# Routing rows sent whole and requested earlier, and the FFN layer's heads turned by DMA as 16-bit halves

### What does this kernel compute?

```python
# second attention: causal, 12 heads of 16, on layernorm(h)
h = h + attn(layernorm(h))
# FFN layer on x = layernorm(h), 4 experts, each takes the 128 tokens of highest probability
probs = softmax(x @ w_router.T)                    # [8, 256, 4]
gate, idx = top_k(swapaxes(probs, 1, 2), 128)
...
hid = masked(y) @ w1.T + b1                        # 768 hidden, then q, k, v
x_attn = softmax(q @ k.T / 4) @ v                  # 12 heads of 16, full
o = concat([gelu(hid[:768]), x_attn]) @ w2.T + b2
z = x + sum over experts of gate * masked(o), its two halves added
```

### What was edited?

- The probabilities of one group of one or two sequences are transposed by TensorE (`choice_rows`), copied by ScalarE to `RW`, and go to DRAM in one transfer of whole rows. Before, each half of each sequence was a transfer of single elements.
- SyncE asks for the row transfers before the input's transposition of its turn, and the broadcast for a sequence is asked for, and its ranks are made, about one step later. The scratch tiles of the ranks go from eight to four.
- In the FFN loop GpSimd splits `ON` into 16-bit parts (`split_heads`), a transposing DMA turns them, and five 16-bit products take the place of two 32-bit ones for each half. The second attention keeps the 32-bit way.
- The small loads of four weights count on the same semaphore as those of the layer norms' weights.

```diff
-        w2o = sb("w2o", [CH, 2, DIM])
+        w2o = sb("w2o", [P, 4, DIM], F16)
...
-        OT = two("OT", [CH, 2, TOKENS])
+        OTh = two("OTh", [P, 4, TOKENS], F16)
...
+        RW = sb("RW", [2 * EXPERTS, TOKENS])
...
-                sp.wait_ge(probs_made, g + 1)
-                for n in range(a, b):
-                    for h in range(HALVES):
-                        sp.dma_start(rows_dram[n, :, h].rearrange("e p -> p e"), PR[:, h, n, :], allow_slow_non_contiguous=True).then_inc(rows_out, 16)
+                sp.wait_ge(rows_copied, g + 1)
+                sp.dma_start(rows_dram[a:b].rearrange("n e h p -> (n e) (h p)"), RW[0:(b - a) * EXPERTS]).then_inc(rows_out, 16)
 
             def rows_to_all(n):
 
-                sp.wait_ge(rows_out, 16 * HALVES * [b for a, b in ROUTE_GROUPS if a <= n < b][0])
+                sp.wait_ge(rows_out, 16 * (1 + [a <= n < b for a, b in ROUTE_GROUPS].index(True)))
                 if n:
-                    sp.wait_ge(ranked, n)
+                    sp.wait_ge(ranked, rank_count(n - 1, EXPERTS - 1))
                 sp.dma_start(w1c_raw[:, 0:TOKENS * EXPERTS], rows_dram[n].rearrange("e h p -> (e h p)").partition_broadcast(P)).then_inc(rows_made, 16)
...
             for n in range(SEQS):
-                transpose_x(B_, b_x_landed, n, n % 2, B_["v"], B_["v"].freed(n))
                 if n == 4:
                     rows_to_dram(0)
                     rows_to_all(0)
                 if n == 6:
                     rows_to_dram(1)
+                if n == 7:
                     rows_to_all(1)
+                transpose_x(B_, b_x_landed, n, n % 2, B_["v"], B_["v"].freed(n))
+
+            def transpose_heads(n, s):
+
+                sp.wait_ge(C_["os"].sem, C_["os"].done(n))
+                if n < 2:
+                    sp.wait_ge(B_["pj"].sem, B_["pj"].done(SEQS - 2 + n))
+                else:
+                    sp.wait_ge(C_["z"].sem, C_["z"].freed(n))
+                sp.wait_ge(o_landed.sem, o_landed.done(n - 1))
+                for h in range(HALVES):
+                    sp.dma_start_transpose(OTh[s][:, :, h * P:(h + 1) * P], OS[s][:, h, :]).then_inc(o_landed.sem, 16)
...
+                if n >= 3:
+                    transpose_heads(n - 3, (n - 3) % 2)
+                if n in (0, 2, 3):
+                    rows_to_dram((2, None, 3, 4)[n])
+                if 1 <= n < SEQS - 1:
+                    rows_to_all(n + 1)
                 if n < 2:
                     transpose_x(C_, c_x_landed, n, n, B_["v"], B_["v"].done(SEQS - 2 + n))
                 else:
                     transpose_x(C_, c_x_landed, n, n % 2, C_["hm"], C_["hm"].freed(n))
                 if n >= 4:
                     store(n - 4, n % 2)
-                if n in (0, 2, 3):
-                    rows_to_dram((2, None, 3, 4)[n])
-                if n + 2 < SEQS:
-                    rows_to_all(n + 2)
             for n in range(SEQS - 4, SEQS):
+                if n < SEQS - 1:
+                    transpose_heads(n + 1, (n + 1) % 2)
...
+            def split_heads(n, s):
+
+                S = C_
+                pool.wait_ge(S["on"].sem, S["on"].done(n))
+                if n >= 2:
+                    pool.wait_ge(o_landed.sem, o_landed.done(n - 2))
+                x, v, src = OS[s], OS[s].rearrange("p a (t c) -> p a t c", t=4), ON[s]
+                nc.gpsimd.tensor_copy(x[:, :, 0:P], src[:, :, 0:P])
+                nc.gpsimd.tensor_copy(v[:, :, 1::2, 0:TAIL], src[:, :, P:DIM].unsqueeze(2).to_broadcast([P, HALVES, 2, TAIL])).then_inc(S["os"].sem, 1)
+                pool.wait_ge(S["os"].sem, S["os"].done(n, 1))
+                nc.gpsimd.tensor_tensor(x[:, :, 2 * P:3 * P], src[:, :, 0:P], x[:, :, 0:P], ALU.subtract)
+                nc.gpsimd.tensor_tensor(x[:, :, P + TAIL:2 * P], src[:, :, P:DIM], x[:, :, P:P + TAIL], ALU.subtract).then_inc(S["os"].sem, 1)
...
+            def choice_copy(g):
+                a, b = ROUTE_GROUPS[g]
+                act.wait_ge(rows_turned, g + 1)
+                if g:
+                    act.wait_ge(rows_out, 16 * g)
+                nc.scalar.copy(RW[0:(b - a) * EXPERTS], bank(0)[0:(b - a) * EXPERTS, 0:TOKENS]).then_inc(rows_copied, 1)
...
-                if 4 <= j <= 7:
-                    rank((j - 4) // 2, 2 * (j % 2))
+                if j in (5, 6, 7, 8):
+                    rank(*((0, 1), (0, 3), (1, 0), (1, 2))[j - 5])
...
             def ranks_heads(j):
 
-                if 4 <= j <= 7:
-                    rank((j - 4) // 2, 2 * (j % 2) + 1)
-                if 8 <= j <= SEQS + 5:
-                    rank(j - 6, 0)
-                    rank(j - 6, 1)
+                if j in (4, 5, 7, 8):
+                    rank(*((0, 0), (0, 2), None, (1, 1), (1, 3))[j - 4])
+                if 9 <= j <= SEQS + 6:
+                    rank(j - 7, 0)
+                    rank(j - 7, 1)
 
             def ranks_scores(j):
 
-                if 8 <= j <= SEQS + 5:
-                    rank(j - 6, 2)
-                    rank(j - 6, 3)
+                if 9 <= j <= SEQS + 6:
+                    rank(j - 7, 2)
+                    rank(j - 7, 3)
...
+            def choice_rows(g):
+                a, b = ROUTE_GROUPS[g]
+                pe.wait_ge(probs_made, g + 1)
+                for h in range(HALVES):
+                    i = nc.tensor.transpose(bank(0)[0:(b - a) * EXPERTS, h * P:(h + 1) * P], PR[:, h, a:b].rearrange("p a b -> p (a b)"), ident[:])
+                i.then_inc(rows_turned, 1)
...
-                    for c in range(2):
-                        i = mm(out, OT[s][:, c, tok], w2o[:, c, :], start=False, stop=(c == 1))
+                    for i_, (kx, kw, K) in enumerate(PASSES):
+                        i = mm(out, OTh[s][0:K, kx, tok], w2o[0:K, kw, :], start=False, stop=(i_ == len(PASSES) - 1))
...
-                    pe.wait_ge(S["o2s"].sem, S["o2s"].done(n))
+                    pe.wait_ge(o_landed.sem, o_landed.done(n))
...
-                if mid:
-                    n, s = mid
-                    pe.wait_ge(S["hf"].sem, S["hf"].done(n))
-                    transposes(bank(6), ON[s], CH, S["on"], n, S["o2"])
```

More of the change, by code:

```diff
@@ L99, in build @@
         idx = sb("idx", [P, SEQS * HALVES], I32)
-        pos = sb("pos", [P, HALVES, DIM])
+        early = sb("early", [P, 5, HALVES, DIM])
+        ln1w, ln1b, pos, ln2w, ln2b = (early[:, i] for i in range(5))
+        later = early[:].rearrange("p a b c -> p (a b c)")
         ident = sb("ident", [P, P])
@@ L116, in build @@
         W12 = sb("W12", [CH + 1, 2, DIM])
[L117 to L120, removed]
         wqkv = sb("wqkv", [P, 4, QKV], F16)
@@ L198, in build @@
         rsum = two("rsum", [P, HALVES, HEADS])
-        OT = two("OT", [CH, 2, TOKENS])
+        OS = [later.bitcast(F16)[:, (6 + 4 * s) * TOKENS:(10 + 4 * s) * TOKENS].rearrange("p (h c) -> p h c", h=HALVES) for s in range(2)]
+        OTh = two("OTh", [P, 4, TOKENS], F16)
+        OT = [t[0:CH].rearrange("p a b -> p (a b)").bitcast(F32).rearrange("p (a b) -> p a b", a=2) for t in OTh]
         h2 = two("h2", [P, HALVES, DIM])
@@ L224, in build @@
         UP = 2.0 ** 60
[L225 to L228, removed]
+        tie = later.bitcast(BF16)[:, 0:HALVES * TOKENS].rearrange("p (h t) -> p h t", h=HALVES)
+        above = [later.bitcast(BF16)[:, (HALVES + i) * TOKENS:(HALVES + i + 1) * TOKENS] for i in range(4)]
         ROWS = w1c_raw[:, 0:TOKENS * EXPERTS].rearrange("p (e t) -> p e t", e=EXPERTS)
+        RW = sb("RW", [2 * EXPERTS, TOKENS])
         rows_dram = nc.dram_tensor("route_rows", (SEQS, EXPERTS, HALVES, P), F32).ap()
@@ L238, in build @@
         ld_idx, ld_pos, ld_const, ld_fold = sem("ld_idx"), sem("ld_pos"), sem("ld_const"), sem("ld_fold")
-        ld_ln, ld_rows, ld_w2 = sem("ld_ln"), sem("ld_rows"), sem("ld_w2")
+        ld_ln, ld_w2 = sem("ld_ln"), sem("ld_w2")
         ld_w1 = sem("ld_w1")
@@ L265, in head_signals @@
                 "rT": 1, "rTs": 1, "s2": chunks2, "exp": chunks2,
-                "o": 1, "or": 1, "ot": 1, "rec": 1, "on": 1, "o2": 1, "o2s": 1,
+                "o": 1, "or": 1, "ot": 1, "rec": 1, "on": 1,
             } | own
@@ L275, in build @@
             "cut": 2, "pj": 1, "h2": 1, "bn3": 1, "ag3": 1, "ve3": 1, "rs3": 3, "x3": 1, "base": 1,
-            "x3T": 1, "x3Ts": 1, "lg": 1, "lgs": 1})
+            "o2": 1, "o2s": 1, "x3T": 1, "x3Ts": 1, "lg": 1, "lgs": 1})
         C_ = head_signals("c", len(FULL), len(FULL), {
-            "gm": 1, "bt": 1, "xm": 1, "hm": 3, "hf": 3, "hl": 3, "z": 1, "zb": 1, "zg": 1, "za": 1})
+            "os": 2, "gm": 1, "bt": 1, "xm": 1, "hm": 3, "hf": 3, "hl": 3, "z": 1, "zb": 1, "zg": 1, "za": 1})
         stored = [sig(f"stored{s}", 8) for s in range(2)]
+        o_landed = sig("o_landed", 32)
         b_x_landed = [sig(f"b_x_landed{s}", 16) for s in range(2)]
@@ L286, in build, with rank_count @@
         sub_made, exp_made, probs_made = sem("sub_made"), sem("exp_made"), sem("probs_made")
```

(100 more changed lines are left out.)

### What does the profiler show before the change?

One profiled execution on the slowest core, in us unless ns is written; L12 is line 12 of the kernel. 1 busy time (PEld: TensorE's weight loads), 2 busy tenths in 40 slices (PEclk: granted clock), 3 DMA queues, 4 the chain that ended last, 5 costly groups with the idle time before them and its releaser, 6 DMA issues.

```text
span 540.2 us, 10781 instructions
## 1 busy us (share of the span) xinstructions
PE 421.3 (78%) x4112; PEld 312.7 (58%) x4112; DVE 334.7 (62%) x774; ACT 261.6 (48%) x405; POOL 231.3 (43%) x391
## 2 busy tenths in 40 slices
PE   0979897874567899479929972877589999999895
PEld 0867786863535665337615560646276776767654
DVE  5006588788765788178647955876557677755601
ACT  0112455555144546426414642494728559477580
POOL 3712144455606146143415737054663353521423
PEclk9979899897678999869959987899989999999989
DMA  4942000000000111100111021202222031120001
GB/s 172 384 159 102 3 0 2 0 0 19 19 2 1 21 22 22 39 12 11 22 40 21 2 25 36 59 2 23 44 43 72 15 75 21 17 35 16 1 16 30
DMA packets 33332, 21.68 MB, mean 40 GB/s; under 512 B 26914, under 2 KB 31108, under 8 KB 32644
## 3 DMA queue, kind: packets, MB, share of 16 engines
q1 hardware_dynamic: 32516, 19.45, 14.0%
q0 software_dynamic: 768, 1.57, 0.8%
HBM read 15.21 MB, written 1.61 MB: 31 GB/s over the span
## 4 chain that ended last, share of the span: by engine, by line
PE 32%; DVE 9%; issue 9%; DMA 7%; ACT 6%; POOL 6%; SPq 3%; POOLq 0%; DVEq 0%; ACTq 0%
PE PS L1285 25%; PE PS L1444 4%; DMA w1c_raw<-route_rows 4%; DMA route_rows<-PR 3%; ACT PT L774 3%; SPq L446 2%; PE PS L1519 2%; PE PS L1315 2%; DVE QS L1068 2%; DVE QS L1103 1%; ACT QT L765 1%; SPq L453 1%; DVE pos L1158 1%; ACT QS L753 1%; POOL PT L601 1%
## 5 line engine op out<-in xcount | busy, mean ns | idle before, releaser
L1103 DVE TENSOR_REDUCE QS<-PS 128x4 f16<-128x1024 f32 (+2 forms) x88 | 100.5, 1178 | 35.7 <-PE PS L1285 34.1
L774 ACT ACTIVATE PT<-PS 128x1024 f32<-128x1024 f32 (+1 forms) x88 | 84.6, 995 | 24.3 <-PE PS L1285 24.3
L1285 PE MATMUL PS<-QT 64*128 64x256 f16 (+1 forms) x768 | 64.1, 266 | 23.4 <-DVE QS L1103 12.3
L1444 PE MATMUL PS<-ident,QS 128*128 128x128 f16 x576 | 41.0, 230 | 34.8 <-DVE QS L1068 31.4
L1285 PEld LDWEIGHTS PS<-QT 64*128 64x128 f16 x768 | 24.8, 95 | 61.4 <-issue 23.3
L1444 PEld LDWEIGHTS PS<-ident,QS 128*128 128x128 f16 x576 | 36.6, 103 | 38.8 <-issue 25.7
L1285 PE MATMUL PS<-PT,VA 128*32 128x256 f32 (+1 forms) x768 | 51.6, 373 | 3.4 <-POOL PT L601 3.0
L524 POOL TENSOR_TENSOR rstd<-rv,half_neg 128x2 f32<-128x2 f32 x24 | 18.2, 757 | 82.0 <-DVE rv L986 81.5
L643 POOL TENSOR_TENSOR fold<-H,fold 128x512 f16<-128x512 f32 x24 | 27.1, 1161 | 55.7 <-ACT H L873 55.7
L601 POOL TENSOR_SCALAR_AFFINE_SELECT PT<-PT 128x1536 f32<-128x1536 f32 x16 | 25.0, 1560 | 39.4 <-ACT PT L774 35.0
L791 ACT COPY OT<-PS 96x512 f32<-96x512 f32 x16 | 9.3, 582 | 65.0 <-PE PS L1315 65.0
(11 more groups left out here) (156 smaller groups left out, 936.5 us busy)
## 6 DMA issues: line engine op xcount, KB each, us to landing
w1c_raw<-route_rows SPq DMA_DIRECT2D x8, 512.0 KB, 4.7
fold<-in_fold_l SPq DMA_DIRECT2D x2, 1158.0 KB
H<-in_w SPq DMA_DIRECT2D x1, 1536.0 KB
out<-h SPq DMA_DIRECT2D x8, 192.0 KB, 2.1
fold<-in_w SPq DMA_DIRECT2D x1, 1344.0 KB, 6.0
fold<-in_fold_r SPq DMA_DIRECT2D x1, 1152.0 KB
w1c_raw<-in_w SPq DMA_DIRECT2D x1, 672.0 KB, 15.1
PT<-in_wqkv SPq DMA_DIRECT2D x1, 576.0 KB
```

What stands on the lines that cost most here:

```text
L774: nc.scalar.activation(dst, pair_view(6 - 2 * (k % 2), nh // 2, w), ACT.Exp, scale=SCALE).then_inc(S["exp"].sem, 1)
L1103: nc.vector.tensor_reduce(dst, pair_view(2 * (k % 2), nh // 2, w), AX.X, ALU.max, negate=True).then_inc(S["max"].sem, 1)
L1285: return nc.tensor.matmul(out, l, r, start=start, stop=stop, skip_group_check=free)
L1444: i = nc.tensor.transpose(dst[:, j * TOKENS + h * P:j * TOKENS + (h + 1) * P], QS[s][:, h, 2 * b:2 * b + 2, :].rearrange("p a b -> p (a b) ...
```

### What were the times without the change?

| | us |
|---|---|
| time, median of 3 runs | 538.65 (537.18 to 544.86) |
| the profiled execution: its time, its span | 542.12, 540.2 |
| busy: TensorE, VectorE, ScalarE, GpSimd | 421.3, 334.7, 261.6, 231.3 |
| granted TensorE clock, mean (of full speed) | 0.916 |
| granted clock at 260 to 290, 320 to 350, 410 to 500 | 0.77, 0.83, 1.00 |
| `w1c_raw<-route_rows`, x8, 512 KB each, issue to landing | 4.7 |
| `xT<-XS`, transposing, x32, issue to landing | 2.5 (two are issued 1.26 apart) |
| late steps in the chain of waits, at the query and key transpositions | 427.19, 449.10, 471.01, 492.92 |
| last copy of heads `OT` in the chain, ScalarE | at 529.50, 0.59 |
| one row copy of 96x512 by ScalarE | 0.58 |

### What happened to the run time?

The edit saved 6.3% of the run time.

The changed kernel takes 508.47 us (median of 10 runs, 503.15 to 508.98). The kernel before took 544.63 us in its ten runs (537.18 to 550.65). The ratio is 0.937, with a 95% interval of 0.933 to 0.942. The profiled executions, one of each kernel, have spans of 498.3 us after and 540.2 us before.

The account below looks back on a forecast made before the run. No engine was taken as full: TensorE bounds late steps, and VectorE's waits for routing rows stop the pipeline. 538.7 - 24.7 - 8 + 3 + 2 + 5 = 516 us; predicted 515, between 502 and 529.

Parts of the forecast that it names:

- That the waits for rows go and that this pays nearly in full: Loops of second attention and FFN: VectorE's waits for broadcast routing rows lie on the chain; nearly all 24.7 us go.
- The size of the waits, 24.7 us: VectorE's three waits for broadcast routing rows in the second attention and FFN loops: 14.0 + 10.7 = 24.7 us.
- the costs, put at 10 us: Added time: 3 us for small row transpositions, 2 us for late steps, 5 us at the end.
- The start from 538.7 us: Time of the kernel before, from which the forecast subtracted its gains and to which it added its costs.
- 1.3 us per step from the heads in 16 bits, 8 us in all: FFN loop, TensorE: ten 16-bit products replace eight 32-bit ones and head transpositions leave; about six steps, 8 us saved.
- 3 us for the small row transpositions: Five small row transpositions, each with a copy of about 0.6 us that TensorE waits for: 3 us at most.
- 2 us for a late input: Late steps: input there at about 443.0, before the projection at 444.9; 2 us allowed for steps where GpSimd's splitting is late.
- The strongest way to the other side: Later ranks, head transpositions queued before the input's: TensorE waits some 6 us in six steps, about 551 us; slower: 0.06.
- 5 us at the end: Last heads: copy and transposition of 0.59 and 0.60 us become split and transfer, 2.2 + 3.8 us unhidden; 5 us more.

### Why was the prediction right, and where its terms missed?

The main cause of the gain is that VectorE no longer stands still for the routing probabilities, and what ended this is the form in which they go to DRAM. Sent as 4-byte pieces, the rows of a group of one sequence let their broadcast be asked for only 9.1 us after the first request, those of a group of two 11.9 us after, and a broadcast asked for right behind such pieces took up to 13 us to land. VectorE stood 35.6 us for the rows, with the pipeline behind it. With whole rows, but the old order of requests, the old steps of the ranks and the old way of the heads, the kernel took 507.1 us, a ratio of 0.935 (0.925 to 0.945) to the kernel before. That is as much as the whole change gives with its 508.5 us, or 0.937.

- **That the waits for rows go and that this pays nearly in full: right.** All four are gone, and the steps around them are 38.8 us shorter. The kernel's time of 508.5 us lies in the range of 502 to 529.
- **The size of the waits, 24.7 us: too small by 10.9 us, the largest miss of a single term.** The forecast took its waits from a stretch that began at 240 us. The first one, 10.9 us, ends at 229.7 us. Over the whole span it is 35.6 us.
- **The total: nearer than its terms, and that is in part luck.** The forecast gain was 23 us, the measured one 36. Four misses partly cancel. The missing wait made the forecast 10.9 us too slow, and the costs, put at 10 us where some 3.4 came, made it 6.6 too slow. The heads, put at 8 us where six steps of 0.59 are 3.5, made it 4.5 too fast. The start from 538.7 us, the median of the first three runs, made it 5.9 too fast, as all ten have 544.6. Together that is 7 us too slow, and 515 against 508.5 is 6.5.
- **Which part of the row change does it: not told apart in the forecast, which named whole rows, earlier requests and later ranks together.** Whole rows alone leave 2.1 us of waits in the old order. The old single elements with early requests and late ranks leave none, but reach only 514.8 us (ratio 0.951, 0.941 to 0.961), since the input's transposition then stands behind them: two steps of 19.8 and 21.1 us instead of 17.6. The two remedies overlap and do not add.
- **1.3 us per step from the heads in 16 bits, 8 us in all: too large.** A late step fell from 21.91 to 21.32 us, 0.59, in the full change and with the heads alone. The forecast added durations that overlap. Four 32-bit products are listed with 0.84 us, but what follows them starts 0.78 us after their start, and behind the five 16-bit ones it starts after 0.51. That is 0.27 us for the first half. For the second half, the stretch with the head transposition, it is 1.12 against 0.81 us, since TensorE then waits 0.24 us for VectorE's copy `QT`.
- **3 us for the small row transpositions: not there.** With the whole row part alone, the three steps that hold the first three of the five (third to fourth, fifth to sixth and seventh to eighth query and key copy) took 54.2 us in sum, before 54.7.
- **2 us for a late input: 0.7 measured.** TensorE waited 3.6 us for the transposed input over the whole span, before 2.9, and all four late steps are 21.32 us, so the shorter slack held. The strongest way to the other side, TensorE waiting 6 us in each of six steps because head transpositions stand ahead of the input's, did not come. With the heads alone the ratio was 1.015 (1.001 to 1.029), but TensorE's waits for the input were 3.4 us there too.
- **5 us at the end: the mechanism is there, the size was 2.7.** This is the end before, and then after, where the last heads go by way of GpSimd and the transfer:

```profile
527.19 0.56 DVE L1117 TENSOR_TENSOR ON<-PS,rsum 128x384 f32<-128x384 f32 x1
...
528.81 0.60 PE L1315 MATMUL PS<-ident,ON 128*96 128x128 f32 x4
...
529.50 0.58 ACT L791 COPY OT<-PS 96x512 f32<-96x512 f32 x1 [3.62 <-PE PS L1315]
...
530.18 1.15 PE L1285 MATMUL PS<-w2h,fold 128*128 128x192 f16 x12 [0.77 <-ACT OT L791]
```

```profile
481.09 0.56 DVE L1165 TENSOR_TENSOR ON<-PS,rsum 128x384 f32<-128x384 f32 x1
...
483.16 0.42 POOL L620 TENSOR_TENSOR early<-ON,early 128x128 f16<-128x128 f32 x1
...
483.61 2.50 SPq L482 DMA_TRANSPOSE OTh<-early  x2
...
487.46 2.08 PE L1332 MATMUL PS<-w2h,fold 128*128 128x192 f16 x12 [4.86 <-DMA OTh<-early]
```

From the heads to the last products it is 6.4 us, and before it was 3.0 (527.19 to 530.18), not the 1.75 us that division, transposition and copy add up to, since the transposition had to queue behind other products. That makes 3.4. Behind it the same twelve products took 2.08 us where they took 1.15, at a granted clock of 0.50 from 487.5 to 490.0 after the 4.86 us of waiting, and from there to the end of the span it was 10.8 us, before 10.0. The stretch between the last query and key copy and these heads was 1.5 us shorter (31.2 and 32.7), which brings the loss down to 2.7.

The heads' part as a whole is therefore about neutral here: 0.59 us in each late step, and 2.7 us lost at the end. No run shows a gain from it beyond the row part (509.8 us without it, 508.5 with it, and their intervals overlap).

The Trainium skill, page "DMA: Bandwidth & Descriptors", section "Rules for kernel authors", says of a strided or non-contiguous last dimension that it becomes one descriptor per element, and to rearrange so that it is contiguous. The trace agrees: the profile of the kernel before and then that of the kernel with whole rows alone count

```profile
DMA packets 33332, 21.68 MB, mean 40 GB/s; under 512 B 26914, under 2 KB 31108, under 8 KB 32644
```

```profile
DMA packets 24949, 21.68 MB, mean 42 GB/s; under 512 B 18498, under 2 KB 22724, under 8 KB 24260
```

That is 8,383 packets fewer for the same bytes, and sixteen transfers of 512 elements are 8,192.

### What carries over to other kernels?

Look at a small transfer's shape before its place in the order: 8 KB as 2,048 single elements in four transfers held a group of two sequences up for 11.9 us, where four transfers of four 512-byte pieces each were through in 2.9. Give a queue's slow members room, or better make them fast: a broadcast of 3.4 to 4.2 us took 13 behind them. Sum a wait over the whole span before pricing it, and take a product's cost from the start of what follows, not from its listed duration.

### What was not expected of the hardware?

- A broadcast pays for what stands before it in the queue even when it doesn't need it. At 318.13 us the kernel before asks for the broadcast of a sequence whose row had long landed, right behind four transfers of single elements at 315.81, and VectorE gets it at 331.09, 13 us later; in the changed kernel such a broadcast lands in 3.4 to 4.2 us. In the trace this wait is put down to "issue", and the chain of waits ends the transfer at 324.4. But the core's DMA moved at most 21 GB/s in any microsecond from 318 to 328 us, and 74, 262 and 90 in the next three, so most of the 512 KB came only then. The Trainium skill, page "DMA: Bandwidth & Descriptors", section "Queues, rings and completion order", says that each DMA engine takes the descriptors of SyncE's row in ring order; the 13 us agree with it.
- SyncE can be held up itself: the broadcast's request behind the elements took 4.49 us to issue at 365.89 in the kernel with the heads alone and 4.39 us at 370.51 in the kernel before, where its others took 0.3 to 0.5.
- The clock fell with the long stops. At 225 to 230 us, in the first wait, TensorE did nothing and its granted clock was 0.50, which is 1.2 GHz, and 0.50 again from 230 to 235; at 279 to 290 us, behind the wait that ended at 277.4, it was 0.68. With whole rows the whole stretch from 200 to 290 us ran at 1.00. A wait of 10.9 us cost a step 11.7. The waits for rows aren't the only such place: with whole rows alone, and no wait for rows there, the clock was 0.50 from 310 to 325 us.
